# Two odd pieces of x issued ahead of the gathers of A, and the bias rows issued behind the last piece

**Trace summary.** The page is one execution under the profiler, slowest core; times in us unless marked ns, Lnnn a source line. Parts: engine busy times, 40 slices in busy tenths (PEclk is TensorE's granted clock), DMA queues, the critical chain, the costliest instruction groups (busy, mean ns, idle before and its releaser), DMA issues.

```text
span 348.6 us, 5325 instructions
## 1 busy us (share of the span) xinstructions
PE 326.8 (94%) x2079; PEld 265.4 (76%) x2079; DVE 148.2 (43%) x330; ACT 74.6 (21%) x152; POOL 91.7 (26%) x84
## 2 busy tenths in 40 slices
PE   7589977999779999999999999999999999999994
PEld 7475445788558888888888888888888888888884
DVE  5815257613804254425442543254325432634064
ACT  1012465211411131113111311131113111311010
POOL 3500201302400226022502350235023502350235
PEclk9879998999879999999999999999999999999999
DMA  6999981009410324142414231423242323030314
GB/s 233 274 353 393 388 259 25 0 24 301 129 36 2 108 60 120 60 120 53 118 60 125 49 114 62 129 47 114 62 130 46 111 60 92 8 107 0 90 32 181
DMA packets 32113, 40.77 MB, mean 117 GB/s; under 512 B 18886, under 2 KB 19142, under 8 KB 31961
## 3 DMA queue, kind: packets, MB, share of 16 engines
q1 hardware_dynamic: 14920, 33.88, 29.5%
q10 hardware_dynamic: 17024, 4.46, 6.7%
q0 software_dynamic: 144, 2.10, 1.7%
HBM read 23.85 MB, written 8.39 MB: 92 GB/s over the span
## 4 chain that ended last, share of the span: by engine, by line
PE 88%; DVE 3%; SPq 2%; DMA 2%; issue 2%; POOL 1%; ACT 1%; POOLq 0%; DVEq 0%; ACTq 0%
PE pY L951 15%; PE pY L953 15%; PE pY L952 15%; PE acc L1008 14%; PE pY L840 4%; PE pY L962 2%; DMA xst<-in_x_dram 2%; PE pG L928 2%; PE pG L929 2%; PE pY L986 2%; PE pG L810 1%; PE acc L951 1%; PE pY L969 1%; PE pG L833 1%; PE acc L953 1%
## 5 line engine op out<-in xcount | busy, mean ns | idle before, releaser
L951 PE MATMUL pY<-wb_hi,x1h 128*128 128x512 f32 x224 | 92.8, 414 | 2.6 <-DVE quant L725 2.6
L953 PE MATMUL pY<-wb_hi,x1h 128*128 128x512 f32 x224 | 88.9, 397 | 0.0
L952 PE MATMUL pY<-wb_lo,x1h 128*128 128x512 f32 x224 | 88.6, 395 | 0.0
L344 POOL TENSOR_TENSOR x1h<-xr,x1h 128x512 fp32r<-128x512 f32 x30 | 39.3, 1330 | 98.3 <-ACT x1h L449 98.3
L351 POOL TENSOR_TENSOR xr<-scaled,xr 128x512 f32<-128x512 f32 x28 | 35.7, 1288 | 110.1 <-DVE scaled L736 110.1
L713 DVE TENSOR_REDUCE mag<-pY 128x1 f32<-128x512 f32 x30 | 20.6, 689 | 83.0 <-PE pY L986 83.0
L951 PEld LDWEIGHTS pY<-wb_hi,x1h 128*128 128x128 f32 x224 | 43.0, 192 | 12.5 <-DVE quant L725 3.0
L1008 PE MATMUL acc<-a_t,w_t 128*128 128x256 bf16 x448 | 51.3, 273 | 0.0
L953 PEld LDWEIGHTS pY<-wb_hi,x1h 128*128 128x128 f32 x224 | 42.7, 191 | 9.7
L1008 PEld LDWEIGHTS acc<-a_t,w_t 128*128 128x128 bf16 x448 | 42.7, 98 | 8.0 <-issue 3.3
L952 PEld LDWEIGHTS pY<-wb_lo,x1h 128*128 128x128 f32 x224 | 43.0, 192 | 7.4
(11 more groups left out here) (171 smaller groups left out, 336.6 us busy)
## 6 DMA issues: line engine op xcount, KB each, us to landing
xr<-in_x_dram SPq DMA_DIRECT2D x16, 512.0 KB, 4.2
out_dram<-xr SPq DMA_DIRECT2D x15, 512.0 KB, 3.1
w_t<-in_W_dram SPq DMA_DIRECT2D x8, 512.0 KB, 15.5
wb_raw<-in_Wb_dram SPq DMA_DIRECT2D x8, 512.0 KB, 13.1
xst<-in_x_dram SPq DMA_DIRECT2D x6, 512.0 KB, 9.4
w_t<-in_W_dram POOLq DMA_DIRECT2D x1, 2048.0 KB, 10.1
lora_r<-b SPq DMA_DIRECT2D x24, 64.0 KB, 2.5
r<-ub SPq DMA_DIRECT2D x21, 64.0 KB, 2.3
```

Of the source, the lines that this page charges most:

```text
L344: nc.gpsimd.tensor_tensor(x1h[:, t % 3, ks, 1, :], xr[(t // 2) % 3][:, t % 2, ks, :], x1h[:, t % 3, ks, 0, :].bitcast(F32), ALU.subtract). ...
L951: nc.tensor.matmul(y_bank(t, half)[:, :], hi, wb_hi[:, k, cols], start=(k == 0), stop=False)
L952: nc.tensor.matmul(y_bank(t, half)[:, :], hi, wb_lo[:, k, cols], start=False, stop=False)
L953: nc.tensor.matmul(y_bank(t, half)[:, :], lo, wb_hi[:, k, cols], start=False, stop=False)
```

**Old kernel.**

| what | value |
|---|---|
| median of 3 runs | 351.17 us (351.05 to 353.18) |
| profiled execution | 351.1 us, span 348.6 us |
| TensorE busy | 326.8 us (94% of the span) |
| VectorE / ScalarE / GpSimd busy | 148.2 / 74.6 / 91.7 us |
| chain that ended last | 88% TensorE, 2% transfers, 2% SP's queue |
| W0, 8 parts of 512 KB | first issued at 15.4 us; 15.5 us from issue to landing (median) |
| odd pieces 2 to 7 | issued from 9.8 to 13.3 us; 6.3 / 9.4 / 12.5 us to landing (min / median / max) |

**Computes.**

```python
# layer 0: per-batch adapter, then a linear layer with a softmax-gated low-rank term
u = (x @ B0[ids0].T) @ A0[ids0].T
x = x + (u @ W0.T + b + ((u @ A) * mix(u)) @ Bmat * 0.5)
# layer 1: linear layer with a per-batch adapter, then an int8 product
y = x @ Wb.T + bb + (x @ A1[ids1].T) @ B1[ids1].T
a_s = max(abs(y), axis=-1) / 127
a = clip(round(y / a_s), -128, 127)
x = x + (a @ W8.T) * a_s * weight_scale
```

**Patch.** SP issues the odd pieces 2 and 3 right behind pieces 0 and 1, before it waits for the ids and issues its four gathers. The two bias rows, which stood ahead of the pieces 2 to 7, now follow piece 7. Nothing else changes (`KH` is 4, `NB` is 8).

```diff
             sp.dma_start(b0_raw[:, :, :, :], B0).then_inc(b0_in, 16)
-            for b in range(2):
+            for b in range(KH):
                 sp.dma_start(odd_piece(b), x[b, :, 1]).then_inc(xo_in[b], 16)
             sp.wait_ge(ids_in, 16)
             for b in range(KH):
...
             sp.dma_start(a0_raw[:, :, :, :], A0).then_inc(a0_in, 16)
             sp.dma_start(early_s[:, :], early).then_inc(early_in, 16)
+            for b in range(KH, NB):
+                sp.dma_start(odd_piece(b), x[b, :, 1]).then_inc(xo_in[b], 16)
             for row in (2 * RZ, 3 * RZ):
                 sp.dma_start(bb_in[row:row + 1, :], bb.rearrange("(o n) -> o n", o=1)).then_inc(bb_loaded, 16)
-            for b in range(2, NB):
-                sp.dma_start(odd_piece(b), x[b, :, 1]).then_inc(xo_in[b], 16)
             sp.dma_start(xr[0][:, 0, :, :], x[0, :, 0]).then_inc(xe_in[0], 16)
```

**Outcome.** Change in run time: +0.76%.

| | before | after |
|---|---|---|
| median | 352.72 us (9 runs, 350.62 to 353.66) | 354.79 us (9 runs, 354.38 to 356.50) |
| profiled execution / span | 351.1 / 348.6 us | 354.86 / 353.1 us |
| ratio to before | | 1.0076 (95% interval 1.0048 to 1.0103) |

The kernel became slower by 0.76%, about 2.7 us: the ratio is that of the means, 355.0 and 352.3 us, while the medians are 2.1 us apart. 350.1 us was forecast. The forecast started from 351.17 us, the median of the first three runs of before; the nine give 352.72, and the profiled one, 351.1 us, was among the faster. So the two spans, 4.5 us apart, show more than the typical loss.

What follows compares the result with a forecast made beforehand. The first 30 us were taken as bound by transfers, with TensorE waiting 3.6 us for pieces. Filling two idle microseconds (0.54 + 0.55 = 1.1 us) gave 351.2 - 1.1 = 350.1 us, between 348.7 and 351.8.

Steps and rivals of the forecast that it cites:

- the path to the end: From the product with W0 on, TensorE runs almost without a break, so the end moves with it: 351.2 - 1.1 us.
- The idle of the transfer engines from 8 to 10 us is filled: While SP issues four gathers, 1 MB queued before them mostly fills two idle microseconds, worth 0.54 + 0.55 = 1.1 us.
- Nearly all of TensorE's wait of 3.6 us for the third and fourth odd piece goes: In the first 30 us, where TensorE first projects the odd pieces of x, nearly all of this 3.6 us goes.
- The delay of the gathers costs less than the wait it replaces: Gathers come about 0.9 us later, perhaps also the transposes at 10.2 us; this costs less than the 3.6 us wait.
- From W0 on the end follows the transfers, 1.1 us earlier: W0's first part, landing about half a microsecond before its product at 28.98 us, is the next gate; moves about 1 us.
- The strongest way to the other side: Bias rows ten microseconds later delay GpSimd's reduction at 29.35 us and r2 by about 1.5 us: 352.3 us; no separate chance.

**Why the prediction missed.**

The forecast was a gain of 1.1 us, within 1%; the kernel became 0.76% slower, 354.79 us, above the range of 348.7 to 351.8. The step that failed is the path to the end: the forecast let the end follow the product with W0 (the matrix of layer 0), and on GpSimd's path, which did set it, it counted nothing for the gap between the work on the bias rows and the reduction.

**The main cause is the move of the bias rows, by way of GpSimd.** With the bias rows alone behind the last piece the kernel took 1.011 of its time before (1.0078 to 1.0142); with only the two pieces moved, it took 0.9991 (0.9954 to 1.0028) and in a second set 1.0018 (0.9967 to 1.0069), no measurable loss. In the changed kernel the rows reach GpSimd at 21.0 us instead of 12.6. Behind its 4.6 us of work on them comes a gap of 7.7 us, and only then the reduction that the gates need, at 33.2 us instead of 29.4. Its input, the maxima of the logits, was ready 2.55 us earlier, against 0.23 us in the kernel before: this lag, 2.3 us more than before, is about the measured loss of 2.7 us. It reaches the end by way of GpSimd's next operation, the low part of the update's matrix, on which ScalarE waits for 3.6 us and in the end TensorE for 2.9 us, just ahead of its first update product. With the bias rows alone moved, the lag was 4.55 us and the loss 3.9. In the kernel before such a gap could not show: GpSimd was done with the rows at 17.3 us and had 12 us to spare until the maxima came.

That the gap belongs to the step from GpSimd's ordinary operations to the reduction, and not to each reduction, was shown with a second reduction right behind the first: it started 0.47 us after it, while the gap ahead of the pair was 7.48 us. With GpSimd's work on the late rows put behind the reduction, the reduction followed the maxima by 0.14 us. The Trainium skill ("GPSIMD Engine Reference", section "Instruction dispatch") says that the first call of a freshly loaded kernel (a routine of GpSimd's own is meant) waits about 6 us for its code, with no instruction in the profile to show it. The traces agree in kind, with 6.4 to 7.7 us ahead of the reduction; that it is code loading no run here shows.

Point by point:

- *The idle of the transfer engines from 8 to 10 us is filled.* Right: 418 and 324 GB/s there, instead of 143 and 119.
- *Nearly all of TensorE's wait of 3.6 us for the third and fourth odd piece goes.* It went to none, but in part by luck: TensorE began on the odd pieces only at 17.8 instead of 12.5 us, as it waited 6.0 us for the gathers, and reached the third at 19.5 us, when in the kernel before both had landed too (by 18.2 us).
- *The delay of the gathers costs less than the wait it replaces.* Wrong for TensorE's start. I put the delay at the 0.9 us by which SP issues them later. They also queue behind the pieces: the last one, issued at 8.5 us, landed 6.2 us later at 14.7, and the transposes began at 15.0 instead of 10.2, 4.8 us later. The quickest of all eight gathers needed 6.1 us to land, before 2.1, so the four that ScalarE issues at unchanged times were slowed as well. The Trainium skill ("DMA: Bandwidth & Descriptors", section "Issuing engines are not separate DMA queues") says that transfers issued by different engines run on the same 16 transfer engines and interleave; the landing times agree.
- *From W0 on the end follows the transfers, 1.1 us earlier.* Wrong. SP did issue W0 1 us earlier (14.45 instead of 15.41 us), but the product with W0 started right behind the first even piece in every trace, and no trace shows TensorE waiting for W0, so its transfer was not the gate. The product came later, not earlier: at 30.5 us, against 29.0 and 30.05 in the two traces of the kernel before.
- *The strongest way to the other side, a slip of GpSimd's chain by 1.5 us to 352.3 us.* The right path and the right side, but the size does not come out of the terms given: rows that come ten microseconds later (at 22.6 us) and 4.55 us of work end at 27.2 us, ahead of the reduction at 29.35, and would not move it. The term left out is the gap of 7.7 us ahead of the reduction, which no row of before shows, as it could only lie under the wait for the maxima. The reduction started 3.9 us later (33.22 against 29.35): 2.3 us by the lag, 1.55 us because the maxima themselves were later. The rows of r1 (ScalarE's part of the update's matrix, which waits for GpSimd's r2) came 4.6 us later (44.35 against 39.73), as the gap ahead of r2 grew too, from 7.3 to 8.3 us.

What stays open is the exact price of the pieces ahead of the gathers: the two sets put it between a gain of 1.6 us and a loss of 2.4 us (0.9954 and 1.0069 of about 353 us), with plain means 0.8 us above before in both. Two traces of the kernel before had the maxima at 29.1 and 30.2 us, so the traces do not settle it either. For the same reason the 1.55 us by which the maxima were late cannot be put down to the gathers.

**What to carry to other kernels.**

Before a small transfer is moved back as unimportant, follow its reader on the in-order engine: what matters is which work stands behind that reader, and whether something is hidden between the two that the wait in the profile now covers. An idle time whose releaser is another engine is only an upper bound of the slack; here, of 12 us, a gap that measured 7.7 us once it showed was not slack. And bulk put ahead of a small urgent transfer can cost it more than the later issue, even if another engine issues it: here, behind 1 MB more, the gathers took 6.1 to 9.4 us to land instead of 2.1 to 4.9.

**What the runs showed of the hardware.**

- GpSimd stood idle for 6.4, 7.5 and 7.7 us between an ordinary operation and `partition_all_reduce` where the maxima were ready before the reduction started, but 0.10 us between two reductions. Between the reduction and the next ordinary operation it stood idle for 7.3 to 8.3 us, of which the last 4.5 to 5.6 us came after that operation's input was ready.
- A VectorE operation with two operands in SBUF (48x256) took 2.12 us instead of 0.42 beside a GpSimd subtraction on a single partition, and ended 0.28 us after it.
